# Building one-hot edge matrices with 68 narrow compares instead of 10 broadcast compares

### What is the reference?

```python
def block(x, src, dst, W, b, dw, W1, b1, W2, b2):          # N = 256, D = 512, H = 2048
    h = relu(layernorm(x))
    adj = zeros(N, N); adj[src, dst] = 1; adj[dst, src] = 1; adj += eye(N)
    adj = adj / max(adj.sum(1), 1)
    cur = h @ W + b; out = dw[0] * cur
    for i in range(3):
        cur = adj @ cur; out += dw[i + 1] * cur
    x = x + relu(out)
    h = relu(layernorm(x))
    # edges and one loop a node, norm = deg(src)^-1/2 * deg(dst)^-1/2
    z = relu(segment_sum(h[src] * norm, dst) @ W1 + b1)
    v = segment_sum(z[src] * norm, dst) @ W2 + b2
    return x + v / group_norm_of_64_features(v)
```

### What was edited?

The one-hots are stored with the tile of a pair outside the node (`2, N` instead of `N, 2`), so that one one-hot row is 256 neighbouring bf16 numbers. Each is written by a compare of the row `column` with the edge's number, a per-partition scalar in f32, instead of a compare of two broadcast tensors for two pairs (or one) at a time. `column` loses its doubled last axis, and so has 256 numbers, not 512. The semaphore that TensorE waits on counts up after each pair.

```diff
--- before.py
+++ after.py
@@ -100,7 +100,7 @@
         z_sb = sb("z_sb", [P, ZR, N])
         z_hi = sb("z_hi", [P, ZR, N], F32R)
         z_lo = sb("z_lo", [P, ZR, N], F32R)
-        onehots = sb("onehots", [P, ONEHOTS, 2, N, 2], BF16)
+        onehots = sb("onehots", [P, ONEHOTS, 2, 2, N], BF16)
 
         count_b = sb("count_b", [P, NT, N], BF16)
         m_t = sb("m_t", [P, NT, N], F32R)
@@ -112,7 +112,7 @@
         s_w1 = work[:, 0, :].rearrange("p (t n) -> p t n", n=N)
         b_hi = sb("b_hi", [P, NT, N], F32R)
         b_lo = sb("b_lo", [P, NT, N], F32R)
-        column = sb("column", [P, N, 2], BF16)
+        column = sb("column", [P, N], BF16)
         row = sb("row", [P, NT])
         ones_r = sb("ones_r", [P, P], F32R)
         eye = sb("eye", [P, NT, N])
@@ -120,7 +120,7 @@
 
         filler = ones_r[:].bitcast(BF16)
         edge_i = sb("edge_i", [P, 2, ET], I32)
-        edge_b = sb("edge_b", [P, PAIRS, 2, 2], BF16)
+        edge_f = sb("edge_f", [P, 2, ET])
         ready = sb("ready", [P, 1])
 
         bias0 = temp[0:1, 0, :]
@@ -298,7 +298,7 @@
 
         @block.gpsimd
         def _(pool):
-            nc.gpsimd.iota(column[:], [[1, N], [0, 2]], base=0, channel_multiplier=0,
+            nc.gpsimd.iota(column[:], [[1, N]], base=0, channel_multiplier=0,
                            allow_small_or_imprecise_dtypes=True).then_inc(iota_done, 1)
             nc.gpsimd.iota(row[:], [[P, NT]], base=0, channel_multiplier=1,
                            allow_small_or_imprecise_dtypes=True).then_inc(iota_done, 1)
@@ -515,13 +515,12 @@
             nc.vector.memset(ones_r[:].bitcast(F32), 1.0).then_inc(ones_done, 1)
             dve.wait_ge(iota_done, 2)
             for t in range(NT):
-                nc.vector.tensor_scalar(eye[:, t, :], column[:, :, 0], row[:, t:t + 1], None,
+                nc.vector.tensor_scalar(eye[:, t, :], column[:], row[:, t:t + 1], None,
                                         ALU.is_equal).then_inc(eye_done, 1)
             dve.wait_ge(eye_done, NT)
             nc.vector.tensor_copy(ident_b[:], ident).then_inc(ident_done, 1)
             dve.wait_ge(edges_in, 32)
-            after(nc.vector.tensor_copy(edge_b[:].rearrange("p q s e -> p s q e"),
-                                        edge_i[:].rearrange("p s (q e) -> p s q e", e=2)))
+            after(nc.vector.tensor_copy(edge_f[:], edge_i[:]))
 
             def onehot(g):
 
@@ -529,11 +528,13 @@
                 if q + n > ONEHOTS:
 
                     dve.wait_ge(counted, q + n - ONEHOTS)
-                full = [P, 2 * n, N, 2]
-                nc.vector.tensor_tensor(
-                    onehots[:, q % ONEHOTS:q % ONEHOTS + n].rearrange("p q s v e -> p (q s) v e"),
-                    edge_b[:, q:q + n].rearrange("p q s e -> p (q s) e").unsqueeze(2).broadcast_to(full),
-                    column[:].unsqueeze(1).broadcast_to(full), ALU.is_equal).then_inc(onehot_done, n)
+                for pair in range(q, q + n):
+                    for e in range(2):
+                        tile = 2 * pair + e
+                        for s in range(2):
+                            last = nc.vector.tensor_scalar(onehots[:, pair % ONEHOTS, s, e, :], column[:],
+                                                           edge_f[:, s, tile:tile + 1], None, ALU.is_equal)
+                    last.then_inc(onehot_done, 1)
 
             onehot(0)
             for t in range(NT):
@@ -811,8 +812,8 @@
                 pe.wait_ge(onehot_done, q + 1)
                 for e in range(2):
                     for s in range(NT):
-                        last = nc.tensor.matmul(ps_count[s][:, 0:N], onehots[:, q % ONEHOTS, 0, s * P:(s + 1) * P, e],
-                                                onehots[:, q % ONEHOTS, 1, :, e], start=q + e == 0,
+                        last = nc.tensor.matmul(ps_count[s][:, 0:N], onehots[:, q % ONEHOTS, 0, e, s * P:(s + 1) * P],
+                                                onehots[:, q % ONEHOTS, 1, e, :], start=q + e == 0,
                                                 stop=q == PAIRS - 1 and e == 1)
                 last.then_inc(counted, 1)
                 if q == 1:
```

### Where does the old version spend its time?

One profiled execution on the slowest core, in us unless ns is written; L12 is line 12 of the kernel. 1 busy time (PEld: TensorE's weight loads), 2 busy tenths in 40 slices (PEclk: granted clock), 3 DMA queues, 4 the chain that ended last, 5 costly groups with the idle time before them and its releaser, 6 DMA issues.

```text
span 107.2 us, 1599 instructions
## 1 busy us (share of the span) xinstructions
PE 88.8 (83%) x567; PEld 74.7 (70%) x567; DVE 81.5 (76%) x130; ACT 44.1 (41%) x88; POOL 66.4 (62%) x60
## 2 busy tenths in 40 slices
PE   6869995839999697279999999999999999999000
PEld 4535783426886375166999999999999999999000
DVE  0597999998989997998928999969996222226890
ACT  1603679201959473152566551187411111116500
POOL 7475599993999935990669999899991000000050
PEclk9999999999999999655599999999999999999955
DMA  3699910191018166004600005970000000000014
GB/s 32 151 361 403 387 55 0 21 329 47 0 6 317 71 130 261 0 0 149 251 0 0 0 0 193 309 287 2 0 0 0 6 0 0 0 0 0 0 49 147
DMA packets 6091, 10.63 MB, mean 99 GB/s; under 512 B 690, under 2 KB 1218, under 8 KB 6084
## 3 DMA queue, kind: packets, MB, share of 16 engines
q1 hardware_dynamic: 5794, 10.51, 29.3%
q10 hardware_dynamic: 290, 0.02, 0.2%
HBM read 10.01 MB, written 0.52 MB: 98 GB/s over the span
## 4 chain that ended last, share of the span: by engine, by line
PE 53%; DVE 32%; POOL 6%; issue 5%; ACT 1%; DVEq 0%; POOLq 0%
PE bank L781 49%; DVE onehots L533 12%; POOL column L301 3%; PE bank L997 2%; PE bank L862 2%; DVE b_lo L612 2%; DVE work L617 2%; DVE poly_lo L624 2%; POOL rstd L314 1%; DVE temp L656 1%; DVE temp L759 1%; DVE node_lo L664 1%; DVE scale L645 1%; POOL rstd L362 1%; DVE stats L541 1%
## 5 line engine op out<-in xcount | busy, mean ns | idle before, releaser
L319 POOL TENSOR_TENSOR wt_lo<-raw,wt_hi 128x512 fp32r<-128x512 f32 x35 | 51.1, 1492 | 7.7 <-ACT wt_hi L384 7.7
L384 ACT ACTIVATE wt_hi<-raw 128x512 fp32r<-128x512 f32 x36 | 20.5, 619 | 4.9 <-DMA raw<-in_L_gnn_W 4.9
L705 DVE CAST z_hi<-z_sb 128x256 fp32r<-128x256 f32 x16 | 13.0, 811 | 12.4 <-ACT z_sb L475 12.4
L781 PE MATMUL bank<-feat_hi,wt_hi 128*128 128x256 f32 x64 | 17.7, 303 | 0.0
L781 PE MATMUL bank<-feat_hi,wt_lo 128*128 128x256 f32 x64 | 17.4, 300 | 0.0
L533 DVE TENSOR_TENSOR onehots<-edge_b,column 128x2048 bf16<-128x2048 bf16 (+1 forms) x10 | 16.4, 1691 | 0.2
L475 ACT ACTIVATE z_sb<-bank,bias 128x256 f32<-128x256 f32 x16 | 7.5, 472 | 20.9 <-PE bank L781 20.9
L707 DVE TENSOR_TENSOR z_lo<-z_sb,z_hi 128x256 fp32r<-128x256 f32 x16 | 15.6, 974 | 0.6
L781 PE MATMUL bank<-wt_hi,z_lo 128*128 128x256 f32 (+1 forms) x48 | 15.4, 320 | 0.0
L781 PE MATMUL bank<-wt_hi,z_hi 128*128 128x256 f32 (+1 forms) x48 | 15.3, 319 | 0.0
L781 PE MATMUL bank<-wt_lo,z_hi 128*128 128x256 f32 (+1 forms) x48 | 15.2, 317 | 0.0
(11 more groups left out here) (138 smaller groups left out, 131.5 us busy)
## 6 DMA issues: line engine op xcount, KB each, us to landing
raw<-in_L_gnn_W SPq DMA_DIRECT2D x9, 1024.0 KB, 6.1
x_sb<-in_x SPq DMA_DIRECT2D x2, 256.0 KB, 4.4
out<-work SPq DMA_DIRECT2D x4, 128.0 KB, 1.8
edge_i<-in_dst ACTq DMA_DIRECT2D x1, 17.0 KB, 1.8
edge_i<-in_src SPq DMA_DIRECT2D x1, 17.0 KB, 2.0
dw_sb<-_L_gnn_diffusion_weights ACTq DMA_DIRECT2D x1, 2.0 KB, 4.2
temp<-in_L_gnn_b ACTq DMA_DIRECT2D x1, 2.0 KB
bias_rows<-in_L_gnn_b SPq DMA_DIRECT2D x1, 8.0 KB, 10.9
```

The lines of the kernel that those rows point to most:

```text
L319: nc.gpsimd.tensor_tensor(wt_lo[:, slot[u], c, :], raw[:, u % RAW, c, :], wt_hi[:, slot[u], c, :].bitcast(F32), ALU.subtract).then_inc(lo_ ...
L384: nc.scalar.activation(wt_hi[:, slot[u], c, :], raw[:, u % RAW, c, :], ACT.Copy).then_inc(hi_done[u], 1)
L705: nc.vector.tensor_copy(z_hi[:, j % ZR, :], z_sb[:, j % ZR, :]).then_inc(z_hi_done, 1)
L781: last = nc.tensor.matmul(bank, stationary, moving, start=start and i == 0, stop=stop and i == len(terms) - 1, skip_group_check=skip_group ...
```

### How long did it take before?

| what | us |
| --- | --- |
| time, median of 3 runs | 109.73 (109.54 to 110.17) |
| span of the profiled execution | 107.2 |
| PE busy | 88.8 |
| DVE busy | 81.5 |
| POOL busy | 66.4 |
| ACT busy | 44.1 |
| DVE compares into `onehots`, ten together | 16.4 |
| PE matmuls on `onehots`, 68 together | 11.3 |

### What was expected?

VectorE and its start were taken to bound the kernel up to 25.3 us. Compares 6.2 us less and iota perhaps 0.7 less, not all arriving, put the counts' end 3.5 us earlier: 106.2 us, range 104.4 to 108.6.

### Did it help?

Run time went up by 2.8%.

| | before | changed |
| --- | --- | --- |
| time, median of 4 runs each, us | 109.89 (109.54 to 110.17) | 112.49 (112.12 to 113.7) |
| span of the profiled execution, us | 107.2 | 110.7 (that execution took 112.53) |
| VectorE busy in the compares, us | 16.4 | 21.2 |
| GpSimd idle ahead of its wt_lo subtractions, us | 7.7 | 10.9 |
| mean granted TensorE clock | 0.926 | 0.868 |

The changed kernel is slower: ratio 1.0285, 95% interval 1.0201 to 1.0368. The two profiled spans lie 3.5 us apart and the medians 2.6 us: the profiled execution of the kernel before has a shorter span than most of its other executions (106.7 to 108.5 us over the later runs). A ratio takes in only executions within 1.5% of the fastest one of their kernel, so it can differ from the quotient of two medians.

A forecast was written before the change was run, and what follows sets the result against it.

The forecast's parts named there:

- What bounds the stage: Count stage, 0.82 to 25.3 us: bound by VectorE and its start, with TensorE waiting for the one-hot compares.
- The price of a compare: Each of the 68 narrow compares on VectorE was to take 0.15 us, 10.2 us in all.
- The estimate of 0.13 us for a whole compare: Narrow bf16 compare on VectorE at four elements a cycle: about 0.13 us, from the skill page, shown by no profile row.
- The sum: VectorE's compares: ten wide ones removed, 16.4 us, and 68 narrow ones added, 10.2 us, so 6.2 us less.
- The shut-out: In the count stage GpSimd's subtractions still shut VectorE out, with one short compare getting in between two of them.
- The start: GpSimd's iota of half the columns should save 1.4 us, of which waiting for edges and x leaves perhaps 0.7.
- What follows: Everything after the counts hangs on the adjacency and moves with it; the long product stage keeps its length.
- The other side: Compares at the eye compare's rate, 0.31 us each, 21.1 us in all, ending at 113.0 us; chance of slower 0.10.

### Why was the prediction wrong?

The measured outcome: 112.49 us beside 109.89, where 106.2 us (104.4 to 108.6) was forecast. The main cause: a narrow compare costs 0.20 us from start to start, about 0.13 of it apart from its columns. So the last 52 of them, those behind the layernorm at 9 us, take 10.24 us where GpSimd leaves them alone, and the eight wide ones that they replace take 7.80. VectorE, which writes one-hots without a pause in both kernels, passes these 2.44 us on to the end of the stage. Besides, GpSimd's seven subtractions, which make the low parts of the weights at the same time, held VectorE back (the shut-out) for 7.55 us in place of 6.21. Against these 3.78 us stand 0.64 us won at the start: the one-hots end 3.14 us later. The undisturbed lengths are from both kernels with these subtractions cut to two columns each.

- **What bounds the stage.** The forecast said VectorE's compares, with TensorE fed by them. Right: in the changed kernel VectorE goes from one compare to the next for 17.87 us. TensorE, at a lower granted clock, was just as late at the end of it; with its clock kept up from 14 us on the kernel took 112.24 us, 0.25 less.
- **The price of a compare** was taken as 0.15 us, from the column rate of the wide form. It measured 0.20 us. With every compare cut in two of 128 columns one cost 0.163 us, and the kernel 119.7 us: so about 0.13 us goes with the instruction and 0.034 with 128 columns. The wide form's rate at full width says nothing on that. An estimate from two widths of each form (256 and 128 columns, 2048 and 512): the 52 narrow compares pay 6.7 us for their starts and 3.5 for their columns; the eight wide ones 0.5 and 7.0, in sum 7.5 where 7.80 was measured. The faster rate was there, and the starts ate more than it gave. By the Trainium skill, "VectorE: DVE Perf Modes", the perf-mode tier table, such a compare runs at four elements a cycle. At the 0.96 GHz that the page gives in "Specifications" 128 columns would take 0.033 us, an estimate; the trace agrees, with 0.034 us. The estimate of 0.13 us for a whole compare, from the same page, is too small; the measurement decides.
- **The sum was made of unlike terms, and this step failed worst.** 68 undisturbed narrow compares (10.2 us) were set against the 16.4 us of the wide ones, which held about 6 us of waiting for GpSimd. That waiting was then booked as saved, though the same subtractions still had to run. Of the 6.9 us gained in this way, start included, the forecast took only 3.4 back for the shut-out and TensorE. Like with like, undisturbed, the narrow compares lose: 10.24 us against 7.80.
- **The shut-out.** The forecast said that one short compare gets in between two subtractions, and the trace shows it: four subtractions in 5.26 us touch six compares, those at both edges included. It drew too little from it. A subtraction holds back VectorE's narrow compares about 1.1 us, of 256 columns or of 128: 7.55 us with 52 compares, 7.3 us with 104. In the changed kernel all seven fall into the compares; before, the last began at 23.17 us, 0.5 us before the compares ended. That this makes most of the 1.34 us more is argued from the timelines, and no run separates it. By the Trainium skill, "SBUF — State Buffer", Who interferes with whom, a VectorE instruction in a 2-port mode and a GpSimd one block each other for the whole instruction, and one with two SBUF inputs contends with a GpSimd instruction that reads SBUF. These stretches agree, with narrow compares of up to 1367 ns beside a median of 278.
- **The start.** GpSimd's iota, which writes the row of column numbers, was to save 1.4 us, of which waiting for the edges and x would leave 0.7. It took 0.35 us in place of 2.90 and so saved 2.55; but x landed at 6.3 us, and 0.64 us came through. The nearness to 0.7 is in part luck: 0.37 us came from the earlier start, and 0.27 from a small GpSimd instruction of the layernorm, `rstd`, which took 0.86 us beside narrow compares and 1.55 beside a wide one.
- **What follows** was to move as one with the adjacency, and did: the long product stage took 47.57 us beside 47.43. It moved the other way than forecast, 3.14 us later at the end of the one-hots and not 3.5 us earlier at the end of the counts.
- **The other side** was named with 113.0 us, and its nearness to the 112.49 measured is luck. It gave every compare the 0.31 us of the compare that writes the identity matrix `eye`. That one is 0.27 us from start to start (two last 0.62 us together, one 0.35), and it took as long when it read its row without a stride. The narrow compares cost 0.20 us; their busy 21.2 us hold about 7.5 us of GpSimd's share, which that way did not have.

That the loss needs the subtractions is shown too: with them cut to two columns each, the changed kernel took 104.42 us and the kernel before 104.60. The 2.44 us are still there, but then TensorE ends the stage of the wide form, and its waits hide 1.5 us of them; the narrow compares start 0.85 us earlier, which makes up for most of the rest. TensorE's granted clock fell to 0.5, its lower level of 1.2 GHz, from 16.6 to 26.8 us, after it had waited 2.1 us; it waited another 2.9 us meanwhile. (A low stretch before 14 us stood in the run with spare matmuls too.) That this has next to no part is shown by 40 spare matmuls in its waits: counting ran at the full granted clock behind them, and the kernel took 112.24 us, 0.25 less.

### What carries over to other kernels?

Set the undisturbed price of the new form against the undisturbed price of the old one, and carry the waiting over as a term of its own: it belongs to the other engine's work, and stays as long as that does. When one instruction of 2048 columns becomes eight of 256, look for the start-to-start time of a short instruction of the same kind, since a rate from wide ones leaves out what each pays to start. And before a stage's engine is relieved, see what the next limit is: here TensorE, for which VectorE waited about 1.5 us in all (0.29 and 1.18) once its wide compares were undisturbed.

### What did the runs show of the hardware?

- The fixed share differs by form. The one-input compare in bf16 with a per-partition scalar took 0.197 us for 256 columns and 0.163 for 128, so about 0.13 us a start. The two-input compare took 1.14 us for 2048 columns ((3.50 - 1.22) / 2) and 0.34 us for 512, so about 0.52 us goes with each 1000 columns and about 0.07 us with the start. By that line, an estimate, a two-input compare of 256 columns would cost 0.20 us as well. Each form was measured at two widths only, and whether the scalar operand or the mode makes the difference is open.
- Which of VectorE and GpSimd is shut out hung on the shape of the compares. Narrow one-input ones let every subtraction in; two-input ones of 512 columns let none through from 12.61 to 19.10 us, in the execution with a trace, and that subtraction took 7.72 us in all. Why is open, and the spread of that kernel's times (109.53 to 112.34 us) suggests that it is not the same each time.
- An iota over 256 columns took 0.35 us, one over 256 columns each written twice 2.90 us: twice the columns, eight times the time.
